# Windowed attention: one product per head on a 64-row half of TensorE, in place of one per pair of heads with block-diagonal keys and values

## The diff under test

Each head gets a product of its own: 64 rows (one half of the array's rows), 32 stationary and 64 moving columns, twice as many products. The head in partitions 0 to 63 writes to the first of the two banks and the other to the second. `k_t` and `v_span` lose the dimension that kept the zeros; the two copies of the keys become one; the vector operations that read the two banks walk over them in the new order. The mask product moves to just ahead of the similarities. A small matmul over the whole array (`claim`) into the first bank of the mix stands ahead of its first half. The number of transfers of the values, and their bytes, stay.

```diff
-        self.k_t = st.sbuf("k_t", [P, 2, PAIRS, 2, WINDOW + P])
-        self.v_span = st.sbuf("v_span", [P, 2, WINDOWS, 2, PAIRS * HEAD_DIM])
+        self.k_t = st.sbuf("k_t", [P, 2, PAIRS, WINDOW + P])
+        self.v_span = st.sbuf("v_span", [P, 2, WINDOWS, PAIRS * HEAD_DIM])
...
+        halved = lambda t: t.rearrange("p (e c d) -> p e c d", e=2, d=HEAD_DIM)
+        by_parity = lambda t: t.rearrange("p (c e d) -> p e c d", e=2, d=HEAD_DIM)
...
+                halves = slice(0, P // 2), slice(P // 2, P)
+
+                def head(t, c, e):
+
+                    return t[:, e * 512 + c * HEAD_DIM:e * 512 + (c + 1) * HEAD_DIM]
...
-                            mm = pe.matmul(sim_ps[rows, c * 2 * SPAN:(c + 1) * 2 * SPAN], q_t[:, c, rows],
-                                           k_t[:, t.s, c, :, w * WINDOW:w * WINDOW + SPAN],
-                                           start=False, stop=(c == PAIRS - 1), skip_group_check=True)
+                            for e, half in enumerate(halves):
+                                mm = pe.matmul(head(sim_ps, c, e)[rows], q_t[half, c, rows],
+                                               k_t[half, t.s, c, w * WINDOW:w * WINDOW + SPAN],
+                                               start=False, stop=(c == PAIRS - 1), skip_group_check=True)
...
+                def claim(dst):
+
+                    pe.matmul(dst[:, 0:1], consts.ident_b[:], consts.ident_b[:, 0:1], start=True, stop=True)
+
                 def mix(t, pairs):
...
-                            mm = pe.matmul(kv_ps[rows, c * P:(c + 1) * P], probs_t[:, c, rows],
-                                           v_span[:, t.s, w, :, c * HEAD_DIM:(c + 1) * HEAD_DIM], start=True, stop=True)
+                            for e, half in enumerate(halves):
+                                mm = pe.matmul(head(kv_ps, c, e)[rows], probs_t[half, c, rows],
+                                               v_span[half, t.s, w, c * HEAD_DIM:(c + 1) * HEAD_DIM], start=True, stop=True)
...
-                    if p1:
-                        if p2:
-                            pe.wait_ge(q_normed, p2.N + 1)
-                        else:
-                            pe.wait_ge(sim_sub, t.N + 1)
-                        onto_mask(p1)
                     if pair(m4):
...
                     if p1:
+                        if p2:
+                            pe.wait_ge(q_normed, p2.N + 1)
+                        else:
+                            pe.wait_ge(sim_sub, t.N + 1)
                         pe.wait_ge(kt_ready, p1.N + 1)
+                        onto_mask(p1)
                         similarities(p1, lower)
...
                         pe.wait_ge(v_moved[t.s], MOVES * (t.M + 1))
+                        claim(kv_ps)
                         mix(t, lower)
...
-                        for e in range(2):
-                            rows = slice(e * HEAD_DIM, (e + 1) * HEAD_DIM)
-                            mm = act.copy(k_t[rows, p1.s, :, e, WINDOW:], turn_ps[rows].rearrange("p (c k) -> p c k", c=PAIRS))
-                        mm.then_inc(kt_ready, 1)
+                        act.copy(k_t[:, p1.s, :, WINDOW:], turn_ps.rearrange("p (c k) -> p c k", c=PAIRS)).then_inc(kt_ready, 1)
...
-                        dve.tensor_tensor(heads(probs[:, p1.s, :]), heads(sim_ps), by_head(top[:, p1.s, :]), ALU.subtract).then_inc(sim_sub, 1)
+                        dve.tensor_tensor(by_parity(probs[:, p1.s, :]), halved(sim_ps), by_head(top[:, p1.s, :]).rearrange("p (e c) k -> p e c k", e=2),
+                                          ALU.subtract).then_inc(sim_sub, 1)
...
-                        dve.tensor_tensor(heads(mixed[:]), heads(kv_ps), by_head(total[:, t.s, :]), ALU.mult).then_inc(mixed_done, 1)
+                        dve.tensor_tensor(by_parity(mixed[:]), halved(kv_ps), by_head(total[:, t.s, :]).rearrange("p (c e) k -> p e c k", e=2),
+                                          ALU.mult).then_inc(mixed_done, 1)
```

More of the change, by code:

```diff
@@ L1028, in keep_values @@
                     for e in range(2):
-                        sp.dma_start(v_span[e * SPAN:e * SPAN + WINDOW, t.s, 0, e, :],
+                        sp.dma_start(v_span[e * SPAN:e * SPAN + WINDOW, t.s, 0, :],
                                      v_rows[P - WINDOW:P, t.s, e, :]).then_inc(v_kept[t.s], 16)
@@ L1037, in move_values @@
                             n = WINDOW if w == 0 else SPAN
-                            sp.dma_start(v_span[(e + 1) * SPAN - n:(e + 1) * SPAN, t.s, w, e, :],
+                            sp.dma_start(v_span[(e + 1) * SPAN - n:(e + 1) * SPAN, t.s, w, :],
                                          v_rows[(w + 1) * WINDOW - n:(w + 1) * WINDOW, t.s, e, :]).then_inc(v_moved[t.s], 16)
@@ L1362, in step @@
                     if p2:
-                        keys = k_t[:, p2.s].rearrange("p c e k -> p (c e) k")
+                        keys = k_t[:, p2.s]
                         if p2.at % NT < 2:
                             act.copy(keys[:, :, 0:WINDOW], consts.zero[:, 0:1].rearrange("p (a k) -> p a k", a=1)
-                                     .to_broadcast([P, HEADS, WINDOW])).then_inc(kt_hist, 1)
+                                     .to_broadcast([P, PAIRS, WINDOW])).then_inc(kt_hist, 1)
                         else:
```

## The program it belongs to

```python
# DEPTH 6, HEADS 16, DIM_HEAD 64, WINDOW 32, batch 2, 1024 tokens, float32
def local_attention(q, k, v):                # b, h, n, d
    w, nw = WINDOW, n // WINDOW
    bq, bk, bv = (t.reshape(b, h, nw, w, d) for t in (q, k, v))
    def look(t):                             # each window with the one before it: 64 keys
        p = jnp.pad(t, ((0, 0), (0, 0), (1, 0), (0, 0), (0, 0)))
        return jnp.concatenate([p[:, :, :nw], p[:, :, 1:]], axis=3)
    bk2, bv2 = look(bk), look(bv)
    sim = jnp.einsum('bhwie,bhwje->bhwij', bq, bk2) * QK_SCALE
    sim = jnp.where(mask, -jnp.finfo(sim.dtype).max, sim)
    attn = jax.nn.softmax(sim, -1)
    return jnp.einsum('bhwij,bhwje->bhwie', attn, bv2).reshape(b, h, n, d)

for l in range(DEPTH):
    q, k, v = split(x @ Wqkv[l], 3)          # l2norm, scales and rotary tables on q and k follow
    x = x + local_attention(q, k, v) @ Wo[l]
    x = x + ffn_layer(shift_tokens(x))       # layer norm, gated GELU
```

## The kernel as it stood

| | before |
|---|---|
| time, median of 3 | 2108.18 us (2106.82 to 2112.9) |
| profiled execution: own time, span | 2108.58 us, 2106.8 us |
| PE (matmuls) busy | 1869.6 us, 89%, 20,373 instructions |
| PEld (weight loads) busy | 1362.4 us, 65%, 20,373 instructions |
| DVE (VectorE) busy | 1665.7 us, 79% |
| ACT (ScalarE) busy | 1372.5 us, 65% |
| POOL (GpSimd) busy | 1209.0 us, 57% |

### Its profile

One profiled execution on the slowest core, in us unless ns is written; L12 is line 12 of the kernel. 1 busy time (PEld: TensorE's weight loads), 2 busy tenths in 40 slices (PEclk: granted clock), 3 DMA queues, 4 the chain that ended last, 5 costly groups with the idle time before them and its releaser, 6 DMA issues. The chain is left out here.

```text
span 2106.8 us, 52514 instructions
## 1 busy us (share of the span) xinstructions
PE 1869.6 (89%) x20373; PEld 1362.4 (65%) x20373; DVE 1665.7 (79%) x2496; ACT 1372.5 (65%) x2231; POOL 1209.0 (57%) x996
## 2 busy tenths in 40 slices
PE   4166689999999999998999998999998999999994
PEld 2144456767776677676777776777776677767774
DVE  7986578888886888887888886888886888878874
ACT  3043367777775777776777776777776777767763
POOL 2224376666665666665666665666665666656641
PEclk7598899999999999999999999999999999999998
DMA  0002022223222223222223222223223232222220
GB/s 26 11 0 83 1 59 70 62 54 80 72 70 55 64 57 90 65 60 65 59 58 85 71 53 64 60 62 82 72 50 71 55 79 72 71 55 60 57 61 21
DMA packets 95219, 124.23 MB, mean 59 GB/s; under 512 B 28012, under 2 KB 42288, under 8 KB 95024
## 3 DMA queue, kind: packets, MB, share of 16 engines
q1 hardware_dynamic: 95024, 121.55, 22.9%
HBM read 20.03 MB, written 1.05 MB: 10 GB/s over the span
## 5 line engine op out<-in xcount | busy, mean ns | idle before, releaser
L1409 POOL TENSOR_TENSOR local_roped<-local_roped,local_turned 128x1024 f32<-128x1024 f32 x192 | 453.9, 2364 | 167.2 <-DVE local_roped L1466 152.1
L1402 POOL TENSOR_TENSOR local_turned<-local_normed,local_tables 128x512 f32<-128x512 f32 x384 | 500.4, 1324 | 0.1
L1400 POOL TENSOR_TENSOR local_hold_p<-all_zero 128x1 f32<-128x1 f32 x192 | 117.5, 612 | 491.1 <-DVE local_normed L1460 485.6
L1454 DVE TENSOR_REDUCE local_sums<-local_squares 128x16 f32<-128x1024 f32 x192 | 233.3, 1215 | 191.8 <-ACT local_squares L1295 191.8
L1089 PE MATMUL psum<-front_wqkv,local_xs_t 128*128 128x512 f32 x768 | 370.8, 606 | 1.5 <-DVE local_probs L1508 0.8
L1098 PE MATMUL psum<-front_wqkv,local_xs_t 128*128 128x512 f32 x384 | 204.0, 613 | 64.3 <-DVE local_hid_t L1471 44.1
L1333 ACT COPY front_k_t<-psum 64x1024 f32<-64x1024 f32 x192 | 193.0, 1005 | 92.9 <-PE psum L1102 91.8
L1466 DVE TENSOR_TENSOR local_roped<-local_normed,local_tables 128x1024 f32<-128x1024 f32 x192 | 238.4, 1242 | 12.4 <-DVE local_normed L1460 4.2
L1460 DVE TENSOR_TENSOR local_normed<-psum,local_rnorm 128x1024 f32<-128x1024 f32 x192 | 231.2, 1204 | 11.4 <-ACT local_rnorm L1302 11.0
L1295 ACT ACTIVATE local_squares<-psum 128x1024 f32<-128x1024 f32 x192 | 196.4, 1023 | 52.3 <-PE psum L1089 49.9
L1370 ACT COPY local_q_t<-psum 128x1024 f32<-128x1024 f32 x96 | 97.2, 1013 | 193.5 <-PE psum L1102 193.5
(11 more groups left out here) (207 smaller groups left out, 3224.7 us busy)
## 6 DMA issues: line engine op xcount, KB each, us to landing
front_v_span<-local_v_rows SPq DMA_DIRECT2D x576, 128.0 KB, 2.4
front_v_span<-local_v_rows SPq DMA_DIRECT2D x380, 64.0 KB, 2.0
front_wqkv<-in_L_ffn_Wqkv SPq DMA_DIRECT2D x18, 512.0 KB, 3.7
front_wo<-in_L_ffn_Wo SPq DMA_DIRECT2D x6, 512.0 KB, 4.8
front_w<-in_L_ffn_W SPq DMA_DIRECT2D x6, 341.0 KB
rwkv_xin<-in_L_attn_x SPq DMA_DIRECT2D x2, 512.0 KB, 4.0
all_rotary<-in_rotary SPq DMA_DIRECT2D x1, 1024.0 KB, 6.7
out<-final_y SPq DMA_DIRECT2D x2, 512.0 KB, 3.2
```

Source lines behind the costliest of these rows:

```text
L1402: pool.tensor_tensor(heads(turned[:])[:, :, half:half + HALF], heads(normed[:, which, t.s, :])[:, :, HALF - half:HEAD_DIM - half], tab[:, ...
L1409: pool.tensor_tensor(roped[:, which, t.s, :], roped[:, which, t.s, :], turned[:], ALU.add).then_inc(roped_done, 1)
L1454: dve.tensor_reduce(sums[:, which, t.s, :], heads(squares[:, which, :]), AX.X, ALU.add).then_inc(summed, 1)
```

## On the chip

About level: a run takes 0.4% less time than it did.

| | before | after |
|---|---|---|
| time, median (13 runs each) | 2109.74 us (2105.58 to 2112.9) | 2100.78 us (2098.06 to 2107.01) |
| ratio, 95% interval | | 0.996 [0.995, 0.9969] |
| profiled execution: own time, span | 2108.58, 2106.8 us | 2100.19, 2098.4 us |

The kernel became 9 us faster, 0.4%. Four lines of the page after: busy time and instructions by engine, and the costliest groups that the change touches (busy us, mean ns, idle before and its releaser).

The account below looks back on a forecast made before the run. TensorE was taken to bound the local stage: -207 us from halved runs and +38 us for the claim left -170 us, of which VectorE waits return a third or more, net about -100: 2005 us, between 1925 and 2180.

Parts of the forecast that it names:

- The saving on TensorE: Local stage, both product groups: 207 us less from halved runs, 38 us added for the claim, leaving -170 us.
- the limit of the whole stage: Local stage: TensorE, busy 382.8 of 400 us, bounds it; only shortening its own queue pays, until VectorE is full.
- If the two row halves overlap as the column tiles do, 0.54 us replaces 1.08: Similarities and mix: each run of products halves from 1.08 to 0.54 us, at most -207 us.
- The weight loads, busy 0.81 us, may set the run.: Similarities and mix: doubled loads overlap but keep their length, so a run falls only to 0.81 us, -104 us.
- The halves' weight loads follow one another, and a run takes 1.62 us: the way to a slower kernel.: Similarities and mix: 1.62 us a run instead of 1.08, +207 us, kernel near 2350 us; chance of slower 0.26.
- The claim costs 0.4 us a tile, 38 us.: Between two tiled runs: one full-array matmul, gaps on both sides and a load, about 0.4 us x96, +38 us.
- Moving the mask product changes its place, not its length.: Mask product on TensorE: moving it leaves its length as it was.
- One of two key copies of 1.0 us goes, off the bounding queue.: ScalarE: one of two key copies of 1.0 us goes, 96 us in all, not on the bounding queue.
- Waits for VectorE's chain give a third or more back.: Reduce, subtract, normalise: with -170 us left VectorE is 86% busy; waits return a third or more, net about -100 us.

## Looking back

### Why the prediction was wrong

The forecast was 2005 us, about 100 us faster; the kernel came to 2100.78 us, 9 us faster (ratio 0.996 [0.995, 0.9969]). The direction held by a small margin, the size did not. Two steps failed. The saving on TensorE was put at 170 us (207 less 38 for the claim) and was some 56; and TensorE was taken for the limit of the whole stage, with a third or more of the saving given back, where every second step gave all of it back.

**The main cause.** The change does take work off TensorE, about 0.6 us in a step with feed-forward work and 0.56 us in one without, some 56 us over 48 steps of each kind (estimates from the two timelines; a step is one turn of the pipeline, and of a layer's 16 steps the first six are an inner loop of three passes, the others written out). Two things take most of it back. In the steps with feed-forward work, the long ones, TensorE was not the limit: a chain over VectorE and GpSimd was. TensorE waited 1.04 us in such a step before and 1.81 us after, and the step stayed at 20.15 and 20.19 us. That is some 29 us (48 x 0.6). It was shown by filling the waits: with 1.9 us of extra transposes in these steps, those of the changed kernel's inner loop grew by 0.15 us, to 20.34, and no wait was left. In the short steps that are written out, outside the inner loop, TensorE stood idle in the middle of its runs of products, waiting for instructions; these steps lost 0.21 us where those of the loop gained 0.48 on average and 0.56 in the median, about 15 us (20 x 0.77). 56 - 29 - 15 leaves some 12 us, of which 9 were measured. Added up over the two traces, the short steps of the inner loop became 8.7 us shorter, the written-out ones 4.1 longer, the long steps 2.2 longer, the steps at the changes of layer 1.4 shorter, and the start and the end 4.6 shorter: 8.4 us of the span.

**"If the two row halves overlap as the column tiles do, 0.54 us replaces 1.08", or 0.81 if the loads keep their length (207 or 104 us).** This term was mis-sized, and it was the base of the sum. A run of products, half of a tile's similarities or mix, went from 1.08 to 0.86 us, and similarities and mix from 414.2 to 345.1 us, 69 us less. With as many products on all 128 rows a run takes 1.03 us to the next work, with the two halves 0.79, with one half's products alone 0.61. So the second half costs 0.18 us on top of the first, where 0 would be a full overlap. If 32 matmuls take as long on one half of the rows as on all, no overlap would be 0.42 us, and some 0.19 us of a run is there whatever the number of products, which no halving takes away (estimates from the 1.03 and 0.61). The Trainium skill, TensorEngine Tiling (Array Packing), section Theoretical Speedup, gives up to 2x for 64 rows; this trace has 1.03 to 0.79, 1.3x.

**The weight loads, busy 0.81 us, may set the run.** Not in the form forecast. With twice as many loads on all rows, a run took 1.03 us against 1.01, so the loads did not bound it before. In the changed kernel 64 loads are busy 0.70 of the 0.79 us; whether they bound it there was not separated.

**The halves' weight loads follow one another, and a run takes 1.62 us: the way to a slower kernel.** It did not come: 0.86 us.

**The claim costs 0.4 us a tile, 38 us.** Too much. The claim is 0.17 us long, the next run starts 0.11 us after the claim's start, and its group is busy 16.9 us. What it does cost is the wait that it makes visible: it is the first work that must wait until VectorE has read the key projection from the same banks, as the mix did before it (20.3 us of idle time before the claims, where the mix had 5.7).

**"Moving the mask product changes its place, not its length."** Nearly: 0.44 us to the next work became 0.53.

**One of two key copies of 1.0 us goes, off the bounding queue.** The size was right: ScalarE's copies fell from 193.0 to 97.0 us. The queue was not always another's: at the five changes of layer TensorE's waits for this copy fell from 6.5 to 1.0 us.

**Waits for VectorE's chain give a third or more back.** Half right: a chain outside TensorE did take the gain back, but wholly, in every second step, and not because VectorE became fuller. I read TensorE's share over 400 us (382.8) as one limit for all steps. The 1.05 us for which TensorE waited in every second step stood in the timeline before; it meant that half of the steps could give nothing. Nor is it VectorE's amount of work: with some 2 us of its reductions left out of every step, the kernel before got 1.0% slower (2132.9 us), and in its timeline VectorE ran into GpSimd earlier. With half of GpSimd's rotary work left out it got 1.5% faster (2077.8 us), so GpSimd is on that chain; and yet the change made the long steps of the loop no shorter on top of that (19.42 and 19.46 us), since TensorE's waits, now mostly for the normalised keys, grew from 0.34 to 1.09 us.

**What the prediction did not have: the number of TensorE's instructions.** They went from 40,746 to 65,514. The kernel before with as many instructions, and no other difference, got idle time inside its runs as well (16.1 us), none of it in the second and third passes of the inner loop, and came to 2121.6 us against 2109.8 in its one run; with 2.2 us of work that needs few instructions added to each short step, the idle time in the changed kernel fell from 36.4 to 9.3 us and the change was worth 22 us, not 9. That these are waits for the supply of instructions is shown by where they end: the instruction packets of 16,384 bytes rose from 132 to 204, and all 50 stretches of over 0.15 us in the changed kernel end 1.19 to 1.73 us after the end of one. In the kernel before with as many instructions all 28 end 1.21 to 1.61 us after one, and the kernel before has none. The trace doesn't say which engine a packet is for. The Trainium skill, Runtime: NRT & Kernel Launch, section Instruction fetch mechanics, says that instructions are fetched one block of 16 KiB after another and that crossing a block is mostly hidden; here, where 128 instructions go in 0.79 us, it was not, with up to 2.4 us in one place.

### What to carry to other kernels

Where steps alternate, look at each kind by itself before summing a gain over all of them: an engine that is busy 96% of a window can still wait once in every second step, and there its work is worth nothing until the chain that it waits for is shortened. Packing small products onto parts of the array saved less here than the ratio of rows (1.3 and not 2), and it is paid for in instructions: in code that is written out, not looped, count them. Taking work off an engine on such a chain can also lose time, if it then runs into another engine, as VectorE into GpSimd here.

### What the runs showed of the hardware

- Two row halves of the array overlap in part: 64 matmuls of 64 columns took 0.79 us on the two halves, 1.03 on all rows, and 32 on one half 0.61 (mean). The order of the halves among the column tiles did not matter (0.79 both ways), and 32 columns in place of 64 saved 0.10 us.
- At 128 rows two runs with the same columns in all took the same time: 32 matmuls of 128 columns 1.01 us and 64 of 64 columns 1.03.
- TensorE can run out of instructions: idle stretches of up to 2.37 us in the middle of a run, each ending 1.19 to 1.73 us after an instruction packet, in code that runs once a layer and in the first pass of a loop, and none in the loop's later passes.
- VectorE and GpSimd hold each other up. A VectorE instruction of 0.31 us took 2.14 while GpSimd added (2.35 us) in the kernel before:

```profile
1340.64 2.35 POOL L1409 TENSOR_TENSOR local_roped<-local_roped,local_turned 128x1024 f32<-128x1024 f32 x1 [0.81 <-DVE local_roped L1466]
...
1340.42 0.31 DVE L1517 TENSOR_SCALAR local_xn<-all_xb,local_mean_var,local_rstd 128x64 f32 x1
...
1340.90 2.14 DVE L1517 TENSOR_SCALAR local_xn<-all_xb,local_mean_var,local_rstd 128x64 f32 x1
```

  By the Trainium skill, SBUF — State Buffer, section SBUF: two separate sides, the two share a pair of ports, which an instruction that needs it holds as an exclusive lock to its end while the other blocks; the trace agrees, the VectorE instruction ending as GpSimd's does (1343.04 against 1342.99).
